# One-hot in two operations, idle products and folds reordered around y(0) and s0, expert 1's subtractions behind y_lo, two idle products in the tail

**Profiler page.** The page is one execution under the profiler, slowest core; times in us unless marked ns, Lnnn a source line. Parts: engine busy times, 40 slices in busy tenths (PEclk is TensorE's granted clock), DMA queues, the critical chain, the costliest instruction groups (busy, mean ns, idle before and its releaser), DMA issues.

```text
span 269.3 us, 6060 instructions; the slowest of 8 cores (265.4 to 269.3 us)
## 1 busy us (share of the span) xinstructions
PE 253.1 (94%) x2330; PEld 169.8 (63%) x2330; DVE 215.7 (80%) x468; ACT 213.6 (79%) x448; POOL 148.2 (55%) x168
## 2 busy tenths in 40 slices
PE   4899999799999999999999899999999999999995
PEld 4673564355555556566555477787787777856394
DVE  4727785888998999878985989998999999747383
ACT  2457766499999999999976989999999999705262
POOL 3139486989986644564000159699689687110043
PEclk9889899999999999999999999999999999999799
DMA  6949909204224222420000422023303300000000
GB/s 125 268 163 241 287 12 276 99 15 148 78 87 150 78 82 92 142 80 12 0 0 4 120 115 98 26 115 119 117 2 117 119 4 0 5 0 2 0 5 5
DMA packets 7950, 22.94 MB, mean 85 GB/s; under 512 B 1185, under 2 KB 2162, under 8 KB 7922
## 3 DMA queue, kind: packets, MB, share of 16 engines
q1 hardware_dynamic: 7922, 22.57, 27.1%
HBM read 22.53 MB, written 0.03 MB: 84 GB/s over the span
## 4 chain that ended last, share of the span: by engine, by line
PE 58%; DVE 19%; ACT 10%; POOL 7%; issue 4%; DMA 1%; POOLq 0%; DVEq 0%
PE ps L478 52%; DVE unit_s L1316 9%; ACT arena L1654 7%; PE ps L481 6%; DVE arena L948 3%; POOL arena L340 3%; ACT arena L1471 2%; DVE arena L952 1%; POOL rstd L346 1%; DVE nmax L1319 1%; DVE q_lo L956 1%; POOL q_hh L340 1%; POOL zat L340 1%; DMA arena<-in_patch_lens 1%; POOL head_root L414 1%
## 5 line engine op out<-in xcount | busy, mean ns | idle before, releaser
L478 PE MATMUL ps<-arena 128*128 128x512 f16 (+8 forms) x1200 | 137.9, 272 | 0.9 <-POOL arena L340 0.5
L1471 ACT ACTIVATE arena<-ps 128x512 f16<-128x512 f32 (+5 forms) x191 | 106.6, 573 | 18.7 <-PE ps L478 10.5
L478 PEld LDWEIGHTS ps<-arena 128*128 128x128 f16 (+3 forms) x1200 | 79.6, 102 | 44.5 <-issue 3.6
L948 DVE TENSOR_TENSOR arena<-ps,arena 64x512 f16<-64x512 f32 (+3 forms) x107 | 71.3, 674 | 10.6 <-ACT arena L1471 8.6
L340 POOL TENSOR_TENSOR arena<-arena 128x512 f16<-128x512 f32 (+1 forms) x64 | 70.8, 1118 | 16.0 <-ACT arena L1471 12.7
L1316 DVE TENSOR_REDUCE unit_s<-ps 128x1 f32<-128x512 f32 (+1 forms) x48 | 40.0, 865 | 2.1 <-PE ps L478 1.0
L956 DVE SCALAR_TENSOR_TENSOR arena<-ps,arena 128x512 f16<-128x512 f32 (+1 forms) x52 | 33.3, 665 | 5.2 <-ACT arena L1471 5.1
L1654 ACT ACTIVATE arena<-ps,nmax 128x1024 f32<-128x1024 f32 x32 | 35.7, 1117 | 1.3 <-DVE nmax L1319 0.6
L481 PEld LDWEIGHTS ps<-cst,arena 128*128 128x128 f32 x265 | 31.1, 141 | 8.2 <-ACT arena L1654 1.0
L481 PE MATMUL ps<-cst,arena 128*128 128x128 f32 x265 | 35.4, 274 | 0.6 <-ACT arena L1654 0.5
L340 POOL TENSOR_TENSOR arena<-wq_sb,arena 128x512 f16<-128x512 f32 x16 | 18.6, 1161 | 27.8 <-ACT wq_sb L1471 27.8
(11 more groups left out here) (220 smaller groups left out, 279.5 us busy)
## 6 DMA issues: line engine op xcount, KB each, us to landing
arena<-in_w SPq DMA_DIRECT2D x16, 512.0 KB, 3.8
arena<-in_w SPq DMA_DIRECT2D x8, 768.0 KB, 5.3
arena<-in_ctxT SPq DMA_DIRECT2D x4, 512.0 KB, 9.9
arena<-in_Wkv SPq DMA_DIRECT2D x2, 512.0 KB, 9.6
arena<-in_Wkv SPq DMA_DIRECT2D x1, 1024.0 KB, 11.5
arena<-in_k_w SPq DMA_DIRECT2D x1, 512.0 KB, 6.2
arena<-in_v_wT SPq DMA_DIRECT2D x1, 512.0 KB, 12.0
wq_sb<-in_Wq SPq DMA_DIRECT2D x1, 512.0 KB, 5.3
```

Source lines behind the costliest of these rows:

```text
L478: return pe.matmul(o, lhsT, rhs, start=start, stop=stop, **k)
L948: return dve.tensor_tensor(o, a, b, op)
L1471: return act.activation(o, i, ACT.Copy, scale=scale)
```

**Old kernel.**

- time, median of 3: 270.01 us (269.96, 270.01, 271.2)
- the profiled execution: 271.02 us, span 269.3 us on core 3
- spans of cores 0 to 7: 265.9, 266.0, 267.6, 269.3, 265.9, 265.9, 265.8, 265.4 us
- mean granted clock of cores 0 to 7: 1.0, 0.994, 0.986, 0.98, 1.0, 0.994, 1.0, 1.0
- busy on core 3: TensorE 253.1 us (94%), VectorE 215.7 (80%), ScalarE 213.6 (79%), GpSimd 148.2 (55%)
- granted clock of core 3: 0.50 from 12.2 to 14.2 us, 0.50 from 251 to 253 us
- granted clock of core 2: 0.51 from 50 to 52 us
- chain that ended last: TensorE 58%, VectorE 19%, ScalarE 10%, GpSimd 7%

**Task.**

```python
def _hnet_depool(h, h_patch_full, patch_lens):           # block 0
    bidx = jnp.cumsum(patch_lens, axis=1) - 1
    boundary_mask = zeros(bsz, seqlen).at[batch, bidx].set(1)
    ...
    plug = jnp.clip(jnp.cumsum(boundary_mask, axis=1) - 1, 0, plen - 1)
    return depool[batch, plug] + h
# block 0: h = einsum('bld,ed->ble', rmsnorm(y0, g_res), W_in) + b_in
#          h_patch = rmsnorm(ctx_2048, g_init)
# block 1: routed linear attention; q, k = (q @ fmq1.T) * (q @ fmq2.T), (k @ fmk1.T) * (k @ fmk2.T)
# block 2: mixture of 16 experts, 4 chosen, gelu
# block 3: cross-attention over 2048 context tokens (keys and values from ctx_2048 @ Wkv)
# block 4: self-attention, 16 heads, with a projection
# block 5: mixture of 8 experts, 2 chosen
```

**Change tried.** The one-hot matrix is made by two tensor operations of 8 chunks each, straight from the float32 iota constant, in place of 16 operations that read a bfloat16 copy of it. Two idle products stand between the two halves of the one-hot products, and one less ahead of them. fold_k(0) is issued ahead of the turn of y(0). ScalarE makes the half of the block-diagonal matrix that the folds read first, and the other half and two constant copies behind the exponential. On VectorE, the counts' clean-up stands ahead of y(0). GpSimd waits for y_lo ahead of expert 1's subtractions, not behind them. Two idle products are added in the tail, between the turn of z4 and the projection.

```diff
--- before.py
+++ after.py
@@ -163,7 +163,6 @@
         t0, e0, wt0 = at(109.5, [S]), at(110, [S]), at(110.5, [S])
         r0T, sq_junk = at(111.5, [S]), at(112, [DC])
         w_inT = cols[:, C_WIN:C_WIN + D]
-        iota_b = at(127.75, [128], BF16)
         patch_i, parts_i = at(113, [NCH], I32), at(113.0625, [3, NCH], I32)
         parts_f, scan = at(113.25, [3 * NCH]), at(113.5, [3 * NCH])
         cum_i, pint = at(113.75, [3, NCH], I32), at(114, [9, NCH], I32)
@@ -385,7 +384,7 @@
 
             low_cT(0)
             low_cT(1)
-            pool.wait_ge(sem("bd_ready"), 1)
+            pool.wait_ge(sem("bd_ready"), 3)
             for part, done in ((q1_hi, "q1_hi"), (q1_lo, "q1_lo")):
                 pool.wait_ge(sem(done), 1)
                 for g in range(2):
@@ -403,6 +402,8 @@
                 else:
                     pool.wait_ge(sem("w1_hi"), e - 1)
                 step(pool.tensor_copy(w0_hi[k][:, F2:], w[:, F2:]))
+                if e == 1:
+                    pool.wait_ge(sem("y_lo"), 1)
                 for c in (slice(0, F2), slice(F2, 2 * F2)):
                     ins = sub(w0_lo[k][:, c], w[:, c], w0_hi[k][:, c])
                 ins.then_inc(sem("w0_split"), 1)
@@ -417,7 +418,6 @@
             inverse_root(root_of(2))
             pool.wait_ge(sem("y_ready"), 3)
             split_w0(1)
-            pool.wait_ge(sem("y_lo"), 1)
             pool.wait_ge(sem("wk_hi"), 1)
             for j in range(2):
                 for t in range(CT):
@@ -551,9 +551,11 @@
                     mm(bank(7, 0, 128), ones[:], ones[:])
 
             pe.wait_ge(sem("const_a"), 1)
-            keep_warm(8)
+            keep_warm(7)
             for c in range(NCH):
                 if c % 8 == 0:
+                    if c:
+                        keep_warm(2)
                     pe.wait_ge(sem("onehot_ready"), c // 8 + 1)
                 last = mm(bank(1, 64, 1), onehot[:, c, :], one_b[:, 0:1], start=(c == 0), stop=(c == NCH - 1))
             last.then_inc(sem("patch_ps"), 1)
@@ -571,19 +573,20 @@
                               bdT[:, 2:4, :].rearrange("p a b -> p (a b)"))
                 last.then_inc(sem("mk_ps"), 1)
 
-            turn_y(0)
             pe.wait_ge(sem("bd_ready"), 1)
             pe.wait_ge(sem("ld_mk"), ndma["ld_mk"])
             fold_k(0)
+            turn_y(0)
             fold_k(1)
             pe.wait_ge(sem("s0_in"), 2)
             o = bank(4, 0, D)
             mm(o, r0T, w_inT, stop=False)
             mm(o, ones[0:1, 0:S], rows[0:1, R_BIN:R_BIN + D], start=False, stop=False)
             pe.wait_ge(sem("s0_in"), 3)
-            mm(o, wt0, u0, start=False).then_inc(sem("s0_ps"), 1)
+            mm(bank(4, 0, D), wt0, u0, start=False).then_inc(sem("s0_ps"), 1)
             tr(bank(5, 384, 128), ident)
             pe.wait_ge(sem("ld_s0"), ndma["ld_s0"])
+            pe.wait_ge(sem("bd_ready"), 2)
             mm(bank(5, 0, 256), q_nat, bdT[:, 0:2, :].rearrange("p a b -> p (a b)")).then_inc(sem("mq_ps"), 1)
             fold_k(2)
             fold_k(3)
@@ -879,6 +882,7 @@
             keep_clock(3)
             pe.wait_ge(sem("z4_ready"), 1)
             tr(bank(5, 0, OWN), z4[0:OWN, :], OWN).then_inc(sem("zT4_ps"), 1)
+            keep_clock(2)
             pe.wait_ge(sem("zT4_ready"), 1)
             mm(o, zT4, w4_sb[:, 3 * D:4 * D], start=False).then_inc(sem("s4o_ps"), 1)
 
@@ -1118,34 +1122,36 @@
             begin(ts(pflt[:, 0, :], P[6], 1.0, ALU.add))
             settle()
             step(stt(pflt[:, 2, :], P[7], 0.0, pflt[:, 0, :], ALU.is_equal, ALU.mult))
-            dve.wait_ge(sem("iota_ready"), 1)
-            for c in range(NCH):
-                ins = ts(onehot[:, c, :], iota_b, pflt[:, 2, c:c + 1], ALU.is_equal)
-                if c % 8 == 7:
-                    ins.then_inc(sem("onehot_ready"), 1)
+            dve.wait_ge(sem("ld_const"), 16)
+            for c in (slice(0, NCH // 2), slice(NCH // 2, NCH)):
+                tt(onehot[:, c, :], bc(pflt[:, 2, c], 2, 128), bc(cst[:, M_IOTA:M_IOTA + 128], 1, NCH // 2), ALU.is_equal)\
+                    .then_inc(sem("onehot_ready"), 1)
 
 
 
             dve.wait_ge(sem("ld_x"), 16)
-            moments(xs[0][:])
-            two = var_eps[:, 0, :]
-            step(ts(two[:, 0:1], var, 1.0 + RMS_EPS, ALU.mult, RMS_EPS * LN_EPS, ALU.add))
-            dve.wait_ge(sem("ssq_ready"), 1)
-            ts(two[:, 1:2], small[:, 4, 0:1], 1.0 / DC, ALU.mult, RMS_EPS, ALU.add).then_inc(sem("var_ready"), 1)
+            step(dve.bn_stats(stats[:], xs[0][:]))
+            begin(dve.bn_aggr(mv[:], stats[:]))
             dve.wait_ge(sem("patch_ps"), 2)
             ts(bnd, bank(1, 64, 1), 1.0, ALU.min).then_inc(sem("bnd_ready"), 1)
+            settle()
+            two = var_eps[:, 0, :]
+            begin(ts(two[:, 0:1], var, 1.0 + RMS_EPS, ALU.mult, RMS_EPS * LN_EPS, ALU.add))
+            dve.wait_ge(sem("ssq_ready"), 1)
+            settle()
+            ts(two[:, 1:2], small[:, 4, 0:1], 1.0 / DC, ALU.mult, RMS_EPS, ALU.add).then_inc(sem("var_ready"), 1)
+            dve.wait_ge(sem("patch_ps"), 3)
+            step(ts(t0, bank(1, 128, S), 1.0, ALU.max, cst[:, M_POS:M_POS + 1], ALU.subtract))
+            ts(e0, t0, 0.0, ALU.max).then_inc(sem("plug_ready"), 1)
             dve.wait_ge(sem("rstd_ready"), 1)
             ts(y[:], xs[0][:], mean, ALU.subtract, rstd[:, 0, 0:1], ALU.mult).then_inc(sem("y_ready"), 1)
             begin(ts(sc(1), rstd[:, 0, 1:2], BCOEF, ALU.mult))
-            dve.wait_ge(sem("patch_ps"), 3)
-            begin(ts(t0, bank(1, 128, S), 1.0, ALU.max, cst[:, M_POS:M_POS + 1], ALU.subtract))
+            dve.wait_ge(sem("ld_s0"), ndma["ld_s0"])
+            ts(w_inT, w_inT, cols[:, C_GRES:C_GRES + 1], ALU.mult).then_inc(sem("s0_in"), 1)
             settle()
-            ts(e0, t0, 0.0, ALU.max).then_inc(sem("plug_ready"), 1)
+            stt(u0, c0[:, 0:D], sc(1), wide[:, W_GINIT:W_GINIT + D], ALU.mult, ALU.mult)
             dve.wait_ge(sem("yT_ps"), 1)
             dve.tensor_copy(r0T, TURN).then_inc(sem("s0_in"), 1)
-            dve.wait_ge(sem("ld_s0"), ndma["ld_s0"])
-            ts(w_inT, w_inT, cols[:, C_GRES:C_GRES + 1], ALU.mult).then_inc(sem("s0_in"), 1)
-            stt(u0, c0[:, 0:D], sc(1), wide[:, W_GINIT:W_GINIT + D], ALU.mult, ALU.mult)
             dve.wait_ge(sem("pw_ready"), 1)
             stt(wt0, t0, 0.0, e0, ALU.is_ge, ALU.mult).then_inc(sem("s0_in"), 1)
             ts(keysT[:, 0, :], cols[:, C_KEYS:C_KEYS + E2], -1.0, ALU.mult)
@@ -1496,17 +1502,19 @@
                 ins.then_inc(sem("route_e"), 1)
 
 
-            act.wait_ge(sem("ld_const"), 16)
-            copy(iota_b, cst[:, M_IOTA:M_IOTA + 128]).then_inc(sem("iota_ready"), 1)
             act.wait_ge(sem("ld_c0"), 16)
             act.activation(sq_junk, c0, ACT.Square, accum_out=small[:, 4, 0:1]).then_inc(sem("ssq_ready"), 1)
-            copy(ident_h[:], ident)
-            copy(head8_h[:], cst[:, M_HEAD8:M_HEAD8 + H1])
+            act.wait_ge(sem("ld_const"), 16)
             act.wait_ge(sem("ld_fm"), 16)
-            for h in range(H1):
-                c = slice(h * DK1, (h + 1) * DK1)
-                ins = copy(bdT[:, :, c], f_t[:, :, c], cst[:, M_HEAD8 + h:M_HEAD8 + h + 1])
-            ins.then_inc(sem("bd_ready"), 1)
+
+            def block_diagonal(half):
+
+                for h in range(H1):
+                    c = (slice(None), half, slice(h * DK1, (h + 1) * DK1))
+                    ins = copy(bdT[c], f_t[c], cst[:, M_HEAD8 + h:M_HEAD8 + h + 1])
+                ins.then_inc(sem("bd_ready"), 1)
+
+            block_diagonal(slice(2, 4))
 
             def wv_high(i):
                 act.wait_ge(sem(f"ld_wv{i}"), 16)
@@ -1525,13 +1533,16 @@
 
             act.wait_ge(sem("plug_ready"), 1)
             act.activation(e0, e0, ACT.Exp, scale=-DT).then_inc(sem("pw_ready"), 1)
+            block_diagonal(slice(0, 2))
+            copy(ident_h[:], ident)
+            copy(head8_h[:], cst[:, M_HEAD8:M_HEAD8 + H1]).then_inc(sem("bd_ready"), 1)
             fold_copy(0)
+            fold_copy(1)
             act.wait_ge(sem("mq_ps"), 1)
             act.activation(mqT[:, 0, :], bank(5, 0, D), ACT.Copy, scale=DK1 ** -0.5)
             copy(mqT[:, 1, :], bank(5, D, D)).then_inc(sem("mq_ready"), 1)
-            fold_copy(1)
+            fold_copy(2)
             wv_high(0)
-            fold_copy(2)
             fold_copy(3)
             cT_high(0)
```

**Outcome.** New time over old: 0.9942, so faster.

The changed kernel takes 268.85 us (median of 20; the kernel before, timed beside it on the same chip, 270.64 us, where its three earlier runs had a median of 270.01 us). The ratio is 0.9942, 95% interval 0.9923 to 0.9961: about 1.6 us faster.

A forecast was written before the change was run, and what follows sets the result against it. TensorE was taken to bound the kernel (94% busy). Full-clock cores summed to about nothing, the slowest to some 2 us, of which two thirds, 1.3 us, would remain off the time before: 268.7 us, range 267.0 to 270.4.

The forecast's parts named there:

- the folds gain nothing on a core that was at full clock: Head: eight fold instructions, 3.49 us, come nearer to 0.24 us each; up to 1.5 us on a core like core 3, otherwise nothing.
- the whole change about nothing there: Whole kernel, core at full clock: 0.5 us gained in the head, 0.4 lost in the middle, 0.1 in the tail.
- The slowest core's extra time: Core 3: its extra time lies mostly where granted clock was 0.50, at 12.2 to 14.2 us and 251 to 253 us.
- The head's shorter path: Head: 0.3 us saved on the one-hot comparisons, another 0.2 to 0.3 us as the first folds no longer wait for y(0).
- The two one-hot operations: Head: two operations of 1024 elements each, estimated at 1.2 us each, in place of sixteen comparisons taking 2.69 us.
- Some 2 us less on the slowest core: Whole kernel, slowest core: 0.5 + 1.0 - 0.4 + 1.0, some 2 us; two thirds expected to remain, 1.3 us.
- The middle: Wait for low half of Wk: y_lo's gain only moves into this stop, which ends 0.4 us later; one idle stretch, some 2 us.
- The rival: Middle: joined idle stretch drops the clock on all cores, costs 1.5 us, leaves slow tail: 271.0 us; slower overall given 0.11.
- The tail: Before the turn of y: two more idle products may keep the clock up, avoiding about 1.3 us; cost 0.1 us at full clock.

**Why the time came out as predicted, and which steps were wrong.**

Two terms first. The head of a core is counted from the start of TensorE's first instruction (a product for a scan, 3.6 to 4.3 us in) to the start of the addition of s0, block 0's output, to x. TensorE's clock, by the first record of the trace, rises to full either early (7.1 to 9.1 us in) or late (12.5 to 14.1 us in); ahead of that it runs at half.

**The main cause of the measured gain is the head.** On all 16 profiled cores with the old head but one it took 11.3 to 13.0 us; with the changed head 21 of 32 cores take 9.4 to 10.4 us and 11 take 11.1 to 11.8 us. The mean goes from 11.8 to 10.2 us. Of these 1.6 us the middle takes 0.3 back, and the tail gives about 0.2, which makes 1.5 us, where the mean core measured 1.4 us less on another chip. Two effects make the head's part:
- The clock that TensorE has just got is no longer lost. Of ten cores that reached full clock early with the old head, nine fell to 0.50 at 10.7 to 12.3 us; of 21 with the changed head, none. In the old head TensorE does one-column one-hot products, then idles 0.86 to 0.95 us, then does the next. Filling that gap alone, in the old order, kept the clock through the head on four of five early cores and gave 10.4 us. The fifth lost it at 12.5 us, in a wait of 1.28 us for ScalarE. Taking the two idle products out of the changed kernel left five of five. So the idle products are enough in the old order and not needed in the new one. There the gap is a little shorter (0.5 to 0.8 us) and the folds start 1.1 us sooner; which of the two keeps the clock was not separated. Nor does a gap of this size always lose it: one core kept its clock through 0.87 us.
- The path is shorter: 9.39 us in the new order against 10.38 us in the old one, both at full clock throughout. On late cores it is worth 0.2 us (11.55 us the mean of nine with the old order, 11.38 us that of fourteen with the new).

The new order alone was not put on the old kernel. Kernels with parts of the change left out or alone stand in for it. On one chip the mean core took 265.8 us before, 265.5 us with only the head's idle products added, 265.0 us with the whole change but those, 265.1 us with the whole change but the tail's. So a gain of 0.7 to 0.8 us remains with either pair of idle products left out.

**The time, 268.7 us forecast and 268.85 measured, is in part luck.** The forecast took a gain of 1.3 us off 270.01 us; the kernel before, timed beside the changed one, took 270.64 us, and by the ratio the gain was 1.6 us. The gain of about the right size came from errors that cancelled: too little was expected on cores whose clock rises early, too much on the others, and the stretches of 0.81 clock were left out.

**The prediction said that the folds gain nothing on a core that was at full clock, and the whole change about nothing there. This is the step that failed.** It took a clock column of 1.00 in the head for full speed, so that only cores with a record of 0.50 could gain the fold time. Five cores of the kernel before had no such record and ran folds at half speed just the same: their clock rose only at 12.5 to 13.9 us. Fold durations show it, 2.90 us for eight instructions on core 0 where full clock needs 1.9. What such a core gains hangs on the kind it draws in the next execution. Late again, it gains 0.2 us in the head and loses 0.3 in the middle and 0.15 in the tail. Early this time, it gains about 2 us: core 4 went from 265.9 to 264.2 us, 2.1 us gained up to s0, 0.3 lost in the middle, 0.15 in the tail. And a core that is really at full clock through the head (one of 16 with the old head) gains 1.0 us there, so 0.55 in all and not nothing. The change is not seen to alter which kind is drawn: 26 of 40 profiled cores were early with the head's two idle products, 15 of 24 without them. The ends of the cores in more executions (23 of 56 as early ones end without the products, 33 of 48 with them on another chip) leave that open. The Trainium skill, page "TensorE: Matmul & The Clock Gate", section "What's actually happening", calls the throttled state the default, which activity releases; the trace agrees: on the early core 4 and the late core 5 alike, fourteen idle instructions from 4.7 us on take 3.33 us, 0.24 us each, where four take 0.61 us once the clock is full.

**The slowest core's extra time was put mostly to its stretches of 0.50, and half of it lay elsewhere.** Core 3 of the kernel before ended 3.4 us behind core 0: 0.3 us of that arose in the head, 1.4 us in the tail, and 1.7 us over two stretches of 0.81 clock that the prediction does not mention (0.9 us at 26 us, 0.8 us at 65 us). In the first of them, core 3 runs 23 products in 4.5 us and core 0 runs 30. The rows are core 3's and then core 0's (busy time and count of TensorE, weight loads, VectorE, ScalarE, GpSimd; granted clock; DMA share; GB/s):

```profile
26.00:30.50 4.50, 4.50 (x23) 2.45 (x23) 3.81 (x12) 4.00 (x12) 3.62 (x4) 0.81 0.99 245
26.00:30.50 4.50, 4.50 (x30) 2.83 (x29) 3.82 (x12) 4.00 (x13) 3.32 (x4) 1.00 0.97 331
```

Such stretches set the end of the changed kernel too. From y of block 2 to y of block 3 its core 5, with no such stretch, takes 94.07 us; its slowest core 7, with one of 15.2 us, takes 96.64 us. In all 18 executions that the ratio counts, the slowest core had a mean granted clock of 0.989 to 0.996, as the cores with such a stretch have in the profiled one (0.989 to 0.997).

**The head's shorter path was put at 0.5 to 0.6 us;** at full clock it is 1.0 us. Of that, 0.2 us is y(0) itself (y starts 6.63 us behind the scan's product, not 6.83), and the rest is the folds: they start 6.3 us behind it, not 7.4, since the one-hot ends 0.3 us earlier and neither y(0) nor the operations for its variance stand ahead of them any more. The two one-hot operations were estimated well: 2.36 us measured, 2.4 estimated, 2.69 before.

**Some 2 us less on the slowest core, of which two thirds would remain, came out as 1.6 us,** for a partly different reason. The slowest core is now one whose clock rises late, or one slowed to 0.81, or both; what none of the 16 cores profiled with the whole change has is a clock lost again in the head or in the tail. On the second chip where the whole change ran the mean core gained 1.4 us and the slowest 0.9 us.

**The middle was right in its mechanism.** The wait for y_lo ahead of expert 1's subtractions was said to move TensorE's stop for the low half of Wk, not remove it, and to cost 0.4 us. With the wait put back the stop ended 4.53 us after y_lo's start, with it moved 4.99, so 0.45 us later; at y of block 3 a cost of 0.3 us is left. The rival was that the joined idle piece of 1.87 us lowers the clock to 0.50 on all cores, costs 1.5 us and gives 271.0 us. It did so on none of 32 profiled cores. The two shorter pieces of the old order were followed by 0.50 at 48 to 50 us on 2 of 32, and that cost 0.9 us where it stands alone. The Trainium skill, "GPSIMD Engine Reference", section "Specifications", says that GpSimd and VectorE share SBUF interfaces and contend when a VectorE instruction has two SBUF inputs. The y_lo subtraction is such an instruction: 1.23 us beside GpSimd's and 0.29 us alone.

**The tail was right.** The two idle products cost 0.15 us (0.1 predicted), and a core that loses the clock there loses 1.2 to 1.4 us (1.3 predicted). Without them 7 of 24 profiled cores fell to 0.50 at 247 to 251 us, with them 0 of 40. By itself this was not resolved in the time: the tail's products alone on the kernel before gave 0.9993 (0.9976 to 1.0010). In the profiled execution the slowest core was one that had lost its clock in the head, which took 13.04 us there.

**Open:** what brings the stretches of 0.81 clock. Cores 2 and 3 of the kernel before had one of 5.3 us at 65 us, and one of 5.1 us at 26 us. In the changed kernel cores 0 to 3 had one of 4.7 to 6.1 us, cores 6 and 7 one of 15.2 us, all from 62 to 65 us on, and core 6, level with core 4 at s0, ended 2.6 us behind it. All came on the first chip; no profiled core on the two other chips had one, with either kernel's order in the middle, so the runs do not tell whether the change makes them likelier. The Trainium skill, page "TensorE: Matmul & The Clock Gate", section "Seeing it yourself", tells of a peak-current limit of 13/16 clock that takes a whole die when three of its cores run dense products. The value agrees (0.81); here it also took two cores of a die and left the other two at full clock.

**What to carry to other kernels.**

Read TensorE's speed in the first 15 us from the durations of like instructions, not from a clock column that may start at an assumed full clock. Where full clock has only just been reached, a short idle piece among tiny products can cost it again; work that needs no late operand (here the folds) or idle products can stand there. On eight cores count how many cores fall into each state: a gain on most cores shows in the time only as far as the slowest of them has it. And before a slow core's extra time is put down to one stretch, compare it stretch by stretch with a core that has none.

**What the hardware showed that was not expected.**

- Full clock begins in one of two places, 7.1 to 9.1 us or 12.5 to 14.1 us after the first instruction, in one and the same kernel and execution: over eight profiled executions 41 cores early and 23 late.
- An idle piece of 1.87 us between dense stretches was followed by a clock of 0.50 on none of 32 profiled cores, while in the old head an idle piece of 0.86 to 0.95 us beside one-column products came ahead of a fall on nine of ten cores that had just reached full clock.
- On one of three chips TensorE's clock was 0.81 for 4.7 to 15.2 us on two or four cores of a die at a time; the longest cost 2.6 us.
